# An attention and mixture-of-experts layer: another order of the feed-forward blocks in the loop over heads, a later tanh, output in whole rows, and three edits ahead of the loop

## The chip, the cores and the metric

The kernel runs on one core of a Trainium2 chip. The core has TensorE (matmul, PE in the profile; its weight loads are PEld), VectorE (DVE), ScalarE (ACT), GpSimd (POOL) and SyncE (SP), which issues most of the DMAs, and 16 DMA engines. The metric is the device time of one execution in microseconds, the median of several runs.

## The reference

x is (1, 4096, 256); 16 heads of 16; 8 experts, 2 per token, hidden size 352, and one shared expert.

```python
xn = _layernorm(x, axis=-1)
x = x + attn(xn, Wq, Wk, Wv) + ffn(xn, ...)
# attn: q, k, v = xn @ W.T in 16 heads
energy = jnp.einsum('bqhd,bkhd->bhqk', q, k)
attn = jax.nn.softmax(energy / jnp.sqrt(jnp.float32(D)), axis=-1)      # D = 256
out = jnp.einsum('bhqk,bkhd->bqhd', attn, v).reshape(B, S, D)
# ffn, for each token: the two best of 8 experts, weighted, and a shared one
h = jax.nn.silu((x @ w1 + b1) * (x @ w3 + b3))
y = h @ w2 + b2
```

## The kernel before, in words

**The first 115 us.** x is loaded into `resid`, normalised (VectorE), transposed and projected to q and k (TensorE), which go to memory in two parts (a rounded one and the rest), so that float32 products come out of three cheaper ones. Then v is projected (`value_rows`), 16 pieces, each copied out of its bank by ScalarE (`s_vc` counts the copies). Meanwhile a bound on the exponents is computed and written to `flag_i`; if it is too high, every engine enters a fallback (`If(flag)`), which finds the true row maxima. With these inputs the flag is 0 and the fallback doesn't run. GpSimd sets `v_head` and two rows of `k_stack` to constants in this stage (lines 860 to 869); it waits with that for `s_nr`, the last norms but one.

**The loop over heads.** A head has two sweeps over 32 key tiles, and in each, two score tiles of 128 keys by 1024 queries per key tile: 128 score tiles. For each, TensorE computes the scores (line 645, two matmuls side by side in the array), ScalarE takes the exponential of the 1024 columns (line 852), and TensorE multiplies with `v_head` (line 658, four column groups; eight matmul records for a key tile). Scores go round three buffers of two banks each (`SB = 3`): `next_scores` waits for the exponential three tiles earlier. `next_values` waits for the exponentials of its key tile. Bank 7 collects the output of a sweep, bank 6 (`F_BANK`) serves the feed-forward part.

**Units.** Heads 1 to 14 carry the feed-forward work as well (`mixed_head`): four turns a head, each with 32 score tiles, 16 key tiles and one of the 55 units (16 of the shared expert, 39 of routed tokens, 256 tokens each). A unit has three "up" blocks of 12 matmuls (`up_both`, line 670, one for each piece of the hidden size), and a "down" block of 18 (`down_tile` twice, line 681) for the unit before. Between them: VectorE takes the gate and product out of bank 6 (lines 1176 and 1181), ScalarE takes one tanh over the whole hidden size (line 843, placed `TANH_LAG` exponentials behind a multiple of 32), VectorE makes the hidden values and splits them (`hidden`, `hidden_hi`, `hidden_lo`), and after the down block `keep` empties bank 6. The third up block waits for that (`s_yc`), the first up block of the next unit for the products. The order of everything is the order in the code: each engine runs its own list, and semaphores join them.

**Routed tokens and the end.** GpSimd scatters rows to slots, stores results and gathers them again; `combine` (VectorE) adds them. At the end SyncE stores `resid`. Columns 0 to 239 are complete before the last head and go out at 2066 us in eight DMAs (line 521); the last 16 columns belong to the last head and go out in two times four DMAs, each four behind a sweep of that head (line 525).

Of the kernel before, what the change touches and what calls it, by code (L numbers as in the profile page):

```python
# [6 lines left out]
D = 256  # L7
H = 16
HD = D // H
# [3 lines left out]
P = 128  # L13
EPS = 1e-5
NT = T // P
QC = 512
CH = 256
NCH = T // QC
TPC = QC // P
# [6 lines left out]
ROWS = SROW + NP_  # L26
# [7 lines left out]
QCH = 4  # L34
# [4 lines left out]
SWEEPS = 2 * H  # L39
# [11 lines left out]
SH = T // CH  # L51
# [2 lines left out]
SZ = SA + ST  # L54
PER_HEAD = 4
UNIT_GROUPS = GH // PER_HEAD
TANH_LAG = 1
BL = 32
NB_ = QC // BL
ROW_LOADS = 4  # L60
# [38 lines left out]
def layer_program(nc, x, wqT, wkT, wvT, gT, gate_b, w1, w3, w2, b13, b2, ident, hones, prefix, ones, steps_c, out):  # L99
    f32 = mybir.dt.float32  # L100
    f32r = mybir.dt.float32r
# [6 lines left out]
    ds = bass.ds  # L108

    ctx = ExitStack()  # L110
    with ctx:
# [3 lines left out]
        def sem(name):  # L115
            return ctx.enter_context(nc.semaphore(name))
# [8 lines left out]
        resid = sb("resid", [P, NT, D], f32)  # L125
# [31 lines left out]
        k_stack = sb("k_stack", [P, T], f32r)  # L157
        q_ring = sb("q_ring", [P, 2, 2 * QC], f32r)
        with ExitStack() as fallback:
            q_every = fallback.enter_context(nc.sbuf_tensor("q_every", [P, T], f32r))  # L160
            q_tile = fallback.enter_context(nc.sbuf_tensor("q_tile", [P, P], f32r))
        probs = sb("probs", [P, NPB, 2 * QC], f32)
        v_all = sb("v_all", [P, NT, VE], f32)
        v_head = sb("v_head", [P, NT, VW], f32)
# [43 lines left out]
        def bank(b, n=1):  # L208
            return PS[:, b * QC:(b + n) * QC]
# [23 lines left out]
        s_gcol = sem("s_gcol")  # L233
        s_flag = sem("s_flag")
        s_gload = sem("s_gload")
        s_gq = sem("s_gq")
        s_gs = sem("s_gs")
        s_gr = sem("s_gr")
        s_gt = sem("s_gt")
# [97 lines left out]
        def _(sp):  # L337
# [177 lines left out]
            next_keys(H - 2, 3)  # L515
            next_queries(H - 2, 1)

            sp.wait_ge(s_resid, SH + SWEEPS - 2)
            for c in range(NCH):
                sp.wait_ge(s_used, (c + 1) * TPC)  # L520
                sp.dma_start(out_v[:, c * TPC:(c + 1) * TPC, 0:D - HD], resid[:, c * TPC:(c + 1) * TPC, 0:D - HD]).then_inc(s_out, 16)
            for sweep in range(2):
                sp.wait_ge(s_resid, SH + SWEEPS - 1 + sweep)
                for c in range(sweep * QCH, (sweep + 1) * QCH):
                    sp.dma_start(out_v[:, c * TPC:(c + 1) * TPC, D - HD:D], resid[:, c * TPC:(c + 1) * TPC, D - HD:D]).then_inc(s_out, 16)
            sp.wait_ge(s_out, 2 * 16 * NCH)


        @block.tensor
        def _(pe):  # L530
# [73 lines left out]
            for n in range(5, NT // 2):  # L604
                value_rows(n)

            pe.wait_ge(s_kone, 2)
            pe.wait_ge(s_flag, 1)
            flag = pe.value_load(flag_i[0:1, 0:1], min_val=0, max_val=1)
            with pe.If(flag):  # L610
                pe.wait_ge(s_vc, NT // 2)
                pe.wait_ge(s_qzero, 1)

                with pe.Fori(0, H) as h:
                    pe.wait_ge(s_gload, h * 64 + 64)
                    pe.sem_inc(s_pass, 1)
                    with pe.Fori(0, NT) as t:
                        pe.wait_ge(s_gq, h * NT + t + 1)
                        for half in range(2):
                            for n in range(4):  # L620
                                col = (4 * half + n) * QC
                                last = pe.matmul(bank(4 * half + n), q_tile[0:ROWS, :], k_stack[0:ROWS, col:col + QC],
                                                 start=True, stop=True)
                            last.then_inc(s_gs, 1)
                        pe.wait_ge(s_gr, h * (2 * NT) + (t * 2 + 2))
                        pe.sem_inc(s_pass, 1)
                pe.wait_ge(s_loop, H * NT)
                for t in range(NT):
                    last = pe.transpose(PS[0:H, t * P:(t + 1) * P], nmax[:, t, :], ident_sb[:, :])
                last.then_inc(s_gt, 1)  # L630
                pe.wait_ge(s_shift, NCH)
            pe.wait_ge(s_vc, NT // 2)


            def scores(h, turn, g):
# [112 lines left out]
            def mixed_head(h):  # L748

                for u in range((h - 1) * PER_HEAD, h * PER_HEAD):  # L750
                    next_scores(2)
                    up_both(u, 0)
                    next_scores(2)
                    next_values(2)
                    next_scores(3)
                    next_values(2)
                    next_scores(2)
                    up_both(u, 1)
                    next_scores(3)
                    next_values(2)  # L760
                    next_scores(3)
                    next_values(2)
                    next_scores(3)
                    down_tile(u - 1, 0)
                    down_tile(u - 1, 1)
                    next_scores(3)
                    next_values(2)
                    next_scores(3)
                    next_values(2)
                    next_scores(3)  # L770
                    next_values(2)
                    next_scores(2)
                    up_both(u, 2)
                    next_scores(2)
                    next_values(2)
                    next_scores(1)

            next_scores(SB)
            plain_head(0)
# [79 lines left out]
        @block.gpsimd  # L859
        def _(pool):  # L860
            nc.gpsimd.memset(hones_b[:, :, :], 0.0).then_inc(s_hb, 1)
            pool.wait_ge(s_nr, NCH - 1)
            nc.gpsimd.memset(v_head[:, :, :], 0.0).then_inc(s_ones, 1)
            pool.wait_ge(s_ones, 1)
            for r in range(2):
# [76 lines left out]
        def _(dve):  # L942
# [95 lines left out]
            with dve.If(flag):  # L1038
                dve.wait_ge(s_tr, NCH)
                dve.wait_ge(s_nr, NCH)  # L1040
                V.memset(q_every[SHIFT:SHIFT + NP_, :].bitcast(f32), 0.0).then_inc(s_qzero, 1)
                with dve.Fori(0, H) as h:
                    with dve.Fori(0, NT) as t:
                        dve.wait_ge(s_qzero, 1)
                        dve.wait_ge(s_gload, h * 64 + 64)
                        V.tensor_copy(q_tile[0:ROWS, :], q_every[0:ROWS, ds(t * P, P)].bitcast(f32)).then_inc(s_gq, 1)
                        for half in range(2):
                            dve.wait_ge(s_gs, h * (2 * NT) + t * 2 + (half + 1))
                            V.reduce_max(gmax[:, half:half + 1], bank(4 * half, 4), axis=AX).then_inc(s_gr, 1)
                        dve.wait_ge(s_gr, h * (2 * NT) + t * 2 + 2)  # L1050
                        V.tensor_scalar(nmax[:, ds(t, 1), ds(h, 1)].rearrange("p a b -> p (a b)"), gmax[:, 0:1],
                                        gmax[:, 1:2], -1.0, ALU.max, ALU.mult).then_inc(s_loop, 1)
                        dve.wait_ge(s_loop, h * NT + t + 1)

                dve.wait_ge(s_sst, 16 * NP_)
                dve.wait_ge(s_gt, 1)
                for n in range(NCH):
                    if n:
                        dve.wait_ge(s_gst, 16 * n)
                    V.tensor_copy(spart[0:H, 0, :], PS[0:H, n * QC:(n + 1) * QC]).then_inc(s_gc, 1)  # L1060
                    dve.wait_ge(s_gc, n + 1)
                    V.tensor_tensor(spart[0:H, 1, :], PS[0:H, n * QC:(n + 1) * QC], spart[0:H, 0, :].bitcast(f32), ALU.subtract).then_inc(s_shift, 1)
# [316 lines left out]
```

## Time and profile before

| | |
|---|---|
| median of 3 runs | 2174.36 us (2170.76 to 2174.9) |
| the profiled execution | 2174.9 us, its span 2172.7 us |
| granted TensorE clock, mean | 0.997 |
| PE, ACT, DVE, POOL busy | 2146.7, 2009.4, 800.6, 246.7 us |
| exponentials (line 852) | 2048, busy 1919.8 us |
| score matmuls, value matmuls | 4096 and 8192 records |

The span runs from the first to the last instruction of the core. TensorE's busy time counts modelled ends and says little on how full it is. A line of a timeline names the start, the duration, engine, line, operation and tiles, merges equal instructions that follow one another (x6), and in brackets gives the idle time ahead and what ended it.

### The profile page before, as it was taken

Reading aid. Unit: us, or ns where it says so; the run is one execution under the profiler, and the core shown is the slowest. Engines: PE = TensorE matmul, PEld = TensorE weight load, DVE = VectorE, ACT = ScalarE, POOL = GpSimd, SP = SyncE. Lnnn points to the kernel's source line nnn. Section 1 sums busy time; section 2 is a strip of 40 time slices with the busy share of each in tenths; the row PEclk is TensorE's granted clock in tenths of the full one; section 3 lists DMA queues with packets and bytes.
Section 4 is the critical chain, followed back from the end, with each engine's and each line's share of the span. In section 5 each row is a group of like instructions: output and inputs, shape, how many; then the busy total and the mean of one; then the engine's idle time right before and its main releaser. Section 6 shows DMA issues by size and latency. Waiting matters only on the chain.

```text
span 2172.7 us, 37941 instructions
## 1 busy us (share of the span) xinstructions
PE 2146.7 (99%) x15618; PEld 964.2 (44%) x15618; DVE 800.6 (37%) x1514; ACT 2009.4 (92%) x2209; POOL 246.7 (11%) x242
## 2 busy tenths in 40 slices
PE   8999999999999999999999999999999999999998
PEld 4632344444444444444444444444444444444322
DVE  6321143344344334334334434334334334544200
ACT  4599999999999999999999999999999999999998
POOL 0100465610000000000000000000000002223200
PEclk9999999999999999999999999999999999999999
DMA  7671334332222222213122222313213222332120
GB/s 245 212 283 33 94 120 128 99 90 65 62 78 63 76 56 79 78 54 85 53 72 70 76 64 70 79 50 82 75 51 89 64 71 73 104 99 64 56 78 3
DMA packets 223595, 187.24 MB, mean 86 GB/s; under 512 B 112039, under 2 KB 194558, under 8 KB 223166
## 3 DMA queue, kind: packets, MB, share of 16 engines
q1 hardware_dynamic: 211598, 149.41, 23.7%
q0 software_dynamic: 11824, 35.40, 5.0%
q8 instruction: 123, 2.02, 0.4%
q14 instruction: 50, 0.41, 0.1%
HBM read 130.21 MB, written 54.53 MB: 85 GB/s over the span
## 4 chain that ended last, share of the span: by engine, by line
PE 92%; ACT 7%; DVE 0%; DMA 0%; issue 0%; DVEq 0%
PE PS L658 41%; PE PS L645 29%; PE PS L670 12%; ACT probs L852 7%; PE PS L681 6%; PE PS L551 3%; PE PS L588 1%; PE PS L540 0%; PE PS L561 0%; DMA resid<-in_x 0%; DVE o_t L1151 0%; DVE stats L957 0%; ACT L852 0%; DVE probs L981 0%; ACT hid L843 0%
## 5 line engine op out<-in xcount | busy, mean ns | idle before, releaser
L852 ACT ACTIVATE probs<-PS 128x1024 f32<-128x1024 f32 x2048 | 1919.8, 1080 | 95.4 <-PE PS L645 80.7
L658 PE MATMUL PS<-probs,v_head 128*32 128x512 f32 x8192 | 1002.4, 601 | 1.3 <-ACT probs L852 1.0
L645 PE MATMUL PS<-q_ring,k_stack 50*128 50x512 f32 x4096 | 740.8, 446 | 6.9 <-ACT probs L852 6.2
L645 PEld LDWEIGHTS PS<-q_ring,k_stack 50*128 50x128 f32 x4096 | 332.6, 184 | 626.6 <-ACT probs L852 567.4
L658 PEld LDWEIGHTS PS<-probs,v_head 128*32 128x32 f32 x8192 | 206.6, 108 | 448.2 <-issue 358.5
L1176 DVE TENSOR_SCALAR gate_in<-PS,bias_sb 128x256 f32<-128x256 f32 x165 | 79.6, 482 | 754.7 <-PE PS L670 722.8
L670 PE MATMUL PS<-x_hi,w_hi 128*128 128x256 f32 (+1 forms) x660 | 201.3, 305 | 0.0
L670 PE MATMUL PS<-x_hi,w_lo 128*128 128x256 f32 (+1 forms) x660 | 186.5, 283 | 0.0
L670 PE MATMUL PS<-x_lo,w_hi 128*128 128x256 f32 (+1 forms) x660 | 185.6, 281 | 0.0
L907 POOL DMA_DIRECT2D slot_y<-y_sb x39 | 27.9, 716 | 1285.0 <-DVE y_sb L1244 1251.5
L670 PEld LDWEIGHTS PS<-x_hi,w_hi 128*128 128x128 f32 (+1 forms) x660 | 118.6, 180 | 60.0 <-issue 60.0
L670 PEld LDWEIGHTS PS<-x_lo,w_hi 128*128 128x128 f32 (+1 forms) x660 | 118.5, 180 | 0.0
L670 PEld LDWEIGHTS PS<-x_hi,w_lo 128*128 128x128 f32 (+1 forms) x660 | 118.4, 179 | 0.0
L681 PE MATMUL PS<-w_hi,hid_hi 128*128 128x256 f32 x330 | 99.0, 300 | 0.0
L1244 DVE COPY y_sb<-PS 128x512 f32<-128x512 f32 x39 | 27.0, 692 | 188.6 <-PE PS L681 188.6
L681 PE MATMUL PS<-w_lo,hid_hi 128*128 128x256 f32 x330 | 93.3, 283 | 0.0
L681 PE MATMUL PS<-w_hi,hid_lo 128*128 128x256 f32 x330 | 93.1, 282 | 0.0
L1205 DVE TENSOR_TENSOR w_lo<-w_raw,w_hi 128x1408 fp32r<-128x1408 f32 x55 | 89.4, 1626 | 1.9
L1181 DVE SCALAR_TENSOR_TENSOR prod<-PS,bias_sb,gate_in 128x256 f32<-128x256 f32 x165 | 79.7, 483 | 5.9
L1151 DVE STREAM_TRANSPOSE o_t<-PS 128x512 f32<-128x512 f32 x32 | 22.9, 717 | 154.9 <-PE PS L658 154.8
L900 POOL DMA_INDIRECT slot_x<-y_sb,pos x64 | 71.2, 1113 | 19.1 <-issue 14.2
L681 PEld LDWEIGHTS PS<-w_hi,hid_hi 128*128 128x128 f32 x330 | 62.8, 190 | 13.2 <-issue 13.2
(132 smaller groups left out, 1092.5 us busy)
## 6 DMA issues: line engine op xcount, KB each, us to landing
w_raw<-in_w SPq DMA_DIRECT2D x110, 352.0 KB
k_stack<-qk_parts SPq DMA_DIRECT2D x120, 128.0 KB
w_raw<-in_w SPq DMA_DIRECT2D x55, 256.0 KB
q_ring<-qk_parts SPq DMA_DIRECT2D x384, 32.0 KB
slot_x<-part_a SPq DMA_DIRECT2D x39, 256.0 KB, 2.4
slot_in<-slot_x SPq DMA_DIRECT2D x156, 64.0 KB, 2.4
slot_y<-y_sb POOLq DMA_DIRECT2D x39, 256.0 KB, 2.5
k_stack<-qk_parts SPq DMA_DIRECT2D x136, 64.0 KB
```

The lines of the kernel that those rows point to most:

```text
L551: last = pe.matmul(bank(2 + j), wqk[:, j // DT, dt, (j % DT) * P:(j % DT + 1) * P], cols, start=(dt == 0), stop=(dt == DT - 1))
L645: last = pe.matmul(bank(2 * score_buffer(turn, g) + r), k_stack[rows, kt * P:(kt + 1) * P], q_ring[rows, sweep, i * QC:(i + 1) * QC], star ...
L658: last = pe.matmul(bank(O_BANK)[VW * j:VW * (j + 1), :], v_head[:, kt, :], probs[:, slot, (j % 2) * QC:(j % 2 + 1) * QC], start=(kt == 0), ...
L670: last = pe.matmul(f_half(w)[0:FT[j], :], a[u % 2][:, w, dt, j * P:j * P + FT[j]], b[:, dt * CH:(dt + 1) * CH], start=(n == 0), stop=(n == ...
L681: last = pe.matmul(f_half(t), a[0:rows, j, t * P:(t + 1) * P], b[0:rows, j, :], start=(n == 0), stop=(n == 8))
L852: nc.scalar.activation(probs[:, prob_slot(g), :], bank(2 * score_buffer(h, g), 2), ACT.Exp, scale=ENERGY_SCALE).then_inc(s_exp, 1)
L900: nc.gpsimd.indirect_dma_start(out=slot_x, out_offset=bass.IndirectOffsetOnAxis(ap=pos[:, u * TPU + t, k:k + 1], axis=0), in_=rows[:, t, : ...
L907: nc.gpsimd.dma_start(slot_y[(u - SA) * CH:(u - SA + 1) * CH, :].rearrange("(t p) d -> p t d", p=P), y_sb[:, u % 2, :].rearrange("p (t d) ...
L1176: V.tensor_scalar(gate_in[0:FT[j], :], f_half(0)[0:FT[j], :], bias_sb[0:FT[j], u % 2, j:j + 1], 0.5, ALU.add, ALU.mult).then_inc(s_gin, 1)
L1181: V.scalar_tensor_tensor(prod[u % 2][0:FT[j], j, :], f_half(1)[0:FT[j], :], bias_sb[0:FT[j], u % 2, 3 + j:4 + j], gate_in[0:FT[j], :], ALU ...
L1205: V.tensor_tensor(w13_lo[u % 2][:, :, :, :], w13_raw[:, :, :, :], w13_hi[u % 2][:, :, :, :].bitcast(f32), ALU.subtract).then_inc(s_w13, 1)
L1244: V.tensor_copy(y_sb[:, u % 2, :], bank(F_BANK)).then_inc(s_yc, 1)
```

## The change

Six edits:

- `mixed_head` puts the blocks in another order among scores and values: before each block two score tiles, and behind it twice "three score tiles, two key tiles".
- `TANH_LAG` goes from 1 to 3.
- The output goes out in whole rows: eight DMAs of 256 columns, the first four behind the first sweep of the last head, the others behind the second.
- TensorE waits for the last value copy (`s_vc`) ahead of reading the flag, not behind the branch.
- The fallback has no `q_tile` and no copy into it, and its inner loop over 32 tiles is written out on TensorE.
- GpSimd's first memset of `v_head` doesn't wait for `s_nr`.

```diff
-TANH_LAG = 1
+TANH_LAG = 3
...
-            sp.wait_ge(s_resid, SH + SWEEPS - 2)
             for c in range(NCH):
                 sp.wait_ge(s_used, (c + 1) * TPC)
-                sp.dma_start(out_v[:, c * TPC:(c + 1) * TPC, 0:D - HD], resid[:, c * TPC:(c + 1) * TPC, 0:D - HD]).then_inc(s_out, 16)
-            for sweep in range(2):
-                sp.wait_ge(s_resid, SH + SWEEPS - 1 + sweep)
-                for c in range(sweep * QCH, (sweep + 1) * QCH):
-                    sp.dma_start(out_v[:, c * TPC:(c + 1) * TPC, D - HD:D], resid[:, c * TPC:(c + 1) * TPC, D - HD:D]).then_inc(s_out, 16)
-            sp.wait_ge(s_out, 2 * 16 * NCH)
+                if c in (0, QCH):
+                    sp.wait_ge(s_resid, SH + SWEEPS - 1 + c // QCH)
+                sp.dma_start(out_v[:, c * TPC:(c + 1) * TPC, :], resid[:, c * TPC:(c + 1) * TPC, :]).then_inc(s_out, 16)
+            sp.wait_ge(s_out, 16 * NCH)
...
+            pe.wait_ge(s_vc, NT // 2)
             pe.wait_ge(s_kone, 2)
             pe.wait_ge(s_flag, 1)
             flag = pe.value_load(flag_i[0:1, 0:1], min_val=0, max_val=1)
             with pe.If(flag):
-                pe.wait_ge(s_vc, NT // 2)
...
-                    with pe.Fori(0, NT) as t:
-                        pe.wait_ge(s_gq, h * NT + t + 1)
+                    for t in range(NT):
...
-            pe.wait_ge(s_vc, NT // 2)
...
                     next_scores(2)
                     up_both(u, 0)
-                    next_scores(2)
+                    next_scores(3)
...
-                    next_scores(3)
+                    next_scores(2)
                     down_tile(u - 1, 0)
                     down_tile(u - 1, 1)
                     next_scores(3)
                     next_values(2)
                     next_scores(3)
                     next_values(2)
+                    next_scores(2)
+                    up_both(u, 2)
                     next_scores(3)
                     next_values(2)
-                    next_scores(2)
-                    up_both(u, 2)
-                    next_scores(2)
+                    next_scores(3)
                     next_values(2)
-                    next_scores(1)
...
             nc.gpsimd.memset(hones_b[:, :, :], 0.0).then_inc(s_hb, 1)
-            pool.wait_ge(s_nr, NCH - 1)
             nc.gpsimd.memset(v_head[:, :, :], 0.0).then_inc(s_ones, 1)
```

TensorE in one unit, from the end of the second up block to the first matmul of the down block. A score tile is two matmuls of line 645, x6 are three of them; `PS` is the accumulator memory. Before:

```order
L670 MATMUL PS<-x_hi,w_lo 128x256
L645 MATMUL PS<-q_ring,k_stack 128x512 x6
L658 MATMUL PS<-probs,v_head 32x512 x8
L645 MATMUL PS<-q_ring,k_stack 128x512 x6
L658 MATMUL PS<-probs,v_head 32x512 x8
L645 MATMUL PS<-q_ring,k_stack 128x512 x6
L681 MATMUL PS<-w_hi,hid_hi 128x256
```

The same place after the change (lines 663, 638, 651 and 674 are 670, 645, 658 and 681 of before):

```order
L663 MATMUL PS<-x_hi,w_lo 128x256
L638 MATMUL PS<-q_ring,k_stack 128x512 x6
L651 MATMUL PS<-probs,v_head 32x512 x8
L638 MATMUL PS<-q_ring,k_stack 128x512 x6
L651 MATMUL PS<-probs,v_head 32x512 x8
L638 MATMUL PS<-q_ring,k_stack 128x512 x4
L674 MATMUL PS<-w_hi,hid_hi 128x256
```

The last score group ahead of the down block has two tiles for three. TensorE again, from the end of the third up block over the end of the unit to the end of the first up block and on to the second, which begins with the last row. Of the first up block only its first and last matmul stand here. Before:

```order
L670 MATMUL PS<-x_hi,w_lo 96x256
L645 MATMUL PS<-q_ring,k_stack 128x512 x4
L658 MATMUL PS<-probs,v_head 32x512 x8
L645 MATMUL PS<-q_ring,k_stack 128x512 x6
L670 MATMUL PS<-x_hi,w_hi 128x256
...
L670 MATMUL PS<-x_hi,w_lo 128x256
L645 MATMUL PS<-q_ring,k_stack 128x512 x4
L658 MATMUL PS<-probs,v_head 32x512 x8
L645 MATMUL PS<-q_ring,k_stack 128x512 x6
L658 MATMUL PS<-probs,v_head 32x512 x8
L645 MATMUL PS<-q_ring,k_stack 128x512 x4
L670 MATMUL PS<-x_hi,w_hi 128x256
```

The same place after the change:

```order
L663 MATMUL PS<-x_hi,w_lo 96x256
L638 MATMUL PS<-q_ring,k_stack 128x512 x6
L651 MATMUL PS<-probs,v_head 32x512 x8
L638 MATMUL PS<-q_ring,k_stack 128x512 x6
L651 MATMUL PS<-probs,v_head 32x512 x8
L638 MATMUL PS<-q_ring,k_stack 128x512 x4
L663 MATMUL PS<-x_hi,w_hi 128x256
...
L663 MATMUL PS<-x_hi,w_lo 128x256
L638 MATMUL PS<-q_ring,k_stack 128x512 x6
L651 MATMUL PS<-probs,v_head 32x512 x8
L638 MATMUL PS<-q_ring,k_stack 128x512 x6
```

Behind the first and the third up block the score groups of two tiles have become groups of three, and the third up block stands one "x6, x8" earlier. On ScalarE all exponentials ahead of the first tanh (between them the one exponential of the router, line 850), the tanh, and the 32 up to the next. Before:

```order
L852 ACTIVATE probs<-PS 128x1024 [waits s_scores] x8
L850 ACTIVATE part_a<-part_a 128x256 [waits s_lg_m]
L852 ACTIVATE probs<-PS 128x1024 [waits s_scores] x154
L843 ACTIVATE hid<-prod 128x768 [waits s_prod]
L852 ACTIVATE probs<-PS 128x1024 [waits s_scores] x32
```

After the change (lines 844 and 835 are 852 and 843 of before):

```order
L844 ACTIVATE probs<-PS 128x1024 [waits s_scores] x8
L842 ACTIVATE part_a<-part_a 128x256 [waits s_lg_m]
L844 ACTIVATE probs<-PS 128x1024 [waits s_scores] x156
L835 ACTIVATE hid<-prod 128x768 [waits s_prod]
L844 ACTIVATE probs<-PS 128x1024 [waits s_scores] x32
```

So the tanh stands behind the 162nd before and behind the 164th now. The first score group of two tiles of this unit makes the 164th and 165th.

## Rows read from the trace of the kernel before

**Rows 1.** The page: DMA rate in 40 slices of the span; the chain that ended last.

```profile
GB/s 245 212 283 33 94 120 128 99 90 65 62 78 63 76 56 79 78 54 85 53 72 70 76 64 70 79 50 82 75 51 89 64 71 73 104 99 64 56 78 3
...
PE 92%; ACT 7%; DVE 0%; DMA 0%; issue 0%; DVEq 0%
```

**Rows 2.** Table of windows: start:end, length, busy time of each engine, clock, DMA.

```profile
1014.80:1047.12 32.32, 32.32 (x251) 15.03 (x247) 13.46 (x24) 30.71 (x34) 0.71 (x1) 1.00 0.28 76
```

**Rows 3.** Tanh and exponential by line: shortest/median/longest ns, first and last start.

```profile
L843 ACT ACTIVATE hid<-prod x55: 847/847/851, 270.5 to 2016.4; 128x768 f32<-128x768 f32 x55
...
L852 ACT ACTIVATE probs<-PS x2048: 1012/1027/1649, 116.2 to 2164.0; 128x1024 f32<-128x1024 f32 x187
```

**Rows 4.** Timeline of TensorE in one unit: start us, duration us.

```profile
1014.80 0.96 PE L645 MATMUL PS<-q_ring,k_stack 50*128 50x512 f32 x6
...
1022.60 0.73 PE L645 MATMUL PS<-q_ring,k_stack 50*128 50x512 f32 x4
...
1024.88 0.98 PE L645 MATMUL PS<-q_ring,k_stack 50*128 50x512 f32 x6
1025.79 1.92 PE L658 MATMUL PS<-probs,v_head 128*32 128x512 f32 x16
1027.64 1.19 PE L645 MATMUL PS<-q_ring,k_stack 50*128 50x512 f32 x6
1028.76 1.92 PE L658 MATMUL PS<-probs,v_head 128*32 128x512 f32 x16
```

**Rows 5.** Timeline of the weight loads at two score groups of that unit.

```profile
1028.33 0.19 PEld L645 LDWEIGHTS PS<-q_ring,k_stack 50*128 50x128 f32 x2 [0.39 <-ACT probs L852]
...
1037.31 0.19 PEld L645 LDWEIGHTS PS<-q_ring,k_stack 50*128 50x128 f32 x2 [0.41 <-ACT probs L852]
```

**Rows 6.** Timeline of ScalarE in that unit.

```profile
1014.65 0.85 ACT L843 ACTIVATE hid<-prod 128x768 f32<-128x768 f32 x1
1015.39 4.68 ACT L852 ACTIVATE probs<-PS 128x1024 f32<-128x1024 f32 x5
...
1025.42 8.58 ACT L852 ACTIVATE probs<-PS 128x1024 f32<-128x1024 f32 x9 [0.33 <-PE PS L645]
```

**Rows 7.** Timeline of VectorE: its first work behind a third up block.

```profile
1012.39 0.48 DVE L1176 TENSOR_SCALAR gate_in<-PS,bias_sb 96x256 f32<-96x256 f32 x1 [7.82 <-PE PS L670]
```

**Rows 8.** Lines of the flag, first scores and table load; instruction packets, 106.9 to 108.2.

```profile
L609 PEldq TENSOR_LOAD <-flag_i x1: 486/486/486, 110.2 to 110.2; - x1
L610 PEldq COMPARE_BRANCH  x1: 231/231/231, 111.0 to 111.0; - x1
L409 SPq TENSOR_LOAD <-flag_i x1: 2089/2089/2089, 98.6 to 98.6; - x1
...
114.89 0.96 PE L645 MATMUL PS<-q_ring,k_stack 50*128 50x512 f32 x6 [0.70 <-ACT v_all L829]
114.86 1.28 ACT L852 ACT_TABLE_LOAD   x1
...
q8 instruction: 1, 0.02, 5.2%
```

**Rows 9.** GpSimd's memset, and VectorE's subtractions beside it and ahead of it.

```profile
80.42 7.07 POOL L866 MEMSET k_stack<- 2x4096 f32 x2
...
L991 DVE TENSOR_TENSOR part_a<-PS,part_a x4: 690/692/692, 80.7 to 83.9; 128x512 fp32r<-128x512 f32 x4
...
L991 DVE TENSOR_TENSOR part_a<-PS,part_a x4: 691/692/692, 60.9 to 67.6; 128x512 fp32r<-128x512 f32 x4
```

**Rows 10.** The end: last issue; DMA from 2168.9 to 2172.7; and from 2067.2 to 2080.

```profile
2168.90 2.02 SPq L525 DMA_DIRECT2D out<-resid  x4
...
DMA  0000000002998203997105996008994000000000
q1 hardware_dynamic: 2112, 0.13, 33.6%
...
q1 hardware_dynamic: 4224, 3.93, 96.7%
```

More of the change, by code:

```diff
@@ L160, in layer_program @@
             q_every = fallback.enter_context(nc.sbuf_tensor("q_every", [P, T], f32r))
-            q_tile = fallback.enter_context(nc.sbuf_tensor("q_tile", [P, P], f32r))
         probs = sb("probs", [P, NPB, 2 * QC], f32)
@@ L235, in layer_program @@
         s_gload = sem("s_gload")
-        s_gq = sem("s_gq")
         s_gs = sem("s_gs")
@@ L621, in _ @@
                                 col = (4 * half + n) * QC
-                                last = pe.matmul(bank(4 * half + n), q_tile[0:ROWS, :], k_stack[0:ROWS, col:col + QC],
+                                last = pe.matmul(bank(4 * half + n), q_every[0:ROWS, t * P:(t + 1) * P], k_stack[0:ROWS, col:col + QC],
                                                  start=True, stop=True)
@@ L1043, in _ @@
                     with dve.Fori(0, NT) as t:
-                        dve.wait_ge(s_qzero, 1)
-                        dve.wait_ge(s_gload, h * 64 + 64)
-                        V.tensor_copy(q_tile[0:ROWS, :], q_every[0:ROWS, ds(t * P, P)].bitcast(f32)).then_inc(s_gq, 1)
                         for half in range(2):
```

## The prediction, made before the change was run

> Three letters are used below for the work of TensorE in the loop over heads. **S** is a group of score matmuls; x4 or x6 of them are two or three score tiles, one exponential of ScalarE each. **V** is a group of value matmuls for two key tiles. **F** is a block of the feed-forward unit: an "up" block (three in a unit) or the "down" block (one). A **unit** is one turn of the loop in `mixed_head`: 32 exponentials, 8 V groups, four F blocks, one tanh. There are 55.
>
> **What bounds the kernel now.** I read the page first: the chain that ended last is TensorE for 92% of the span, ScalarE for 7% [rows 1]. Then the table of windows: a unit is 32.3 us long, with ScalarE busy for 30.7 of them and TensorE shown busy throughout at full clock [rows 2]. The tanh starts give the same for all units: (2016.4 - 270.5) / 54 = 32.33 us [rows 3]. So 55 x 32.3 = 1780 us, 82% of the span, are these units, and the question is what fills 32.3 us. "Busy" doesn't tell it, since the ends of matmuls are modelled; starts do. In the timeline of TensorE [rows 4] a V group takes 1.85 us to the next start (1025.79 to 1027.64), an S of x6 0.91 (1024.88 to 1025.79), and an S of x4 with its up block 2.28 (1022.60 to 1024.88). One S of x6 is longer: 1.12 us (1027.64 to 1028.76). The weight loads name the cause: before the third pair of that group, and again at 1037.31, they wait 0.39 and 0.41 us for an exponential [rows 5], and the groups end 0.22 to 0.24 us late. TensorE is therefore the bound, at 31.83 us of work a unit, plus two waits of 0.24 for a score buffer (there are three).
>
> **Why exactly two waits.** After an F block ScalarE has run dry, so it follows TensorE directly. Put the start of the S of x6 behind the block at 0. Its first exponential starts at 0.54 (1024.88 to 1025.42 [rows 4, 6]); exponentials follow one another by (4.68 - 1.03) / 4 = 0.91 and take 1.03 [rows 3, 6]; the third is done at 0.54 + 1.83 + 1.03 = 3.40, and the buffer is seen free some 0.05 later, at 3.45. The next S of x6 starts at 0.91 + 1.85 = 2.76 and needs that buffer for its third pair, 0.45 later, at 3.21: a wait of 0.24. The group after it doesn't wait, since the delay has let ScalarE catch up. And where either of the two S groups is x4, no third pair stands there to wait. So the rule of this loop: each stretch "F, S x6, V, S x6" costs 0.24 us. The unit of before has it twice, behind the second up block and behind the down block; behind the other two up blocks an S of x4 stands.
>
> **The order of the loop (42.9 us slower).** The new unit is four times "S x4, F, S x6, V, S x6, V", as the listings of the change show. The counts are the same: 32 score tiles, 8 V groups, 12 S groups (eight x6, four x4), the same F blocks. So TensorE's own work stays at 31.83 us. But the stretch that waits now stands behind all four blocks: four waits for two, + 2 x 0.24 = 0.48 us.
>
> **The tanh two exponentials later (in the same sum).** In before it stands where it costs almost nothing: it starts at 1014.65 and the next exponential at 1015.39, which could not have started before its scores, 1014.80 + 0.54 = 1015.34 [rows 4, 6]. It falls on the time in which ScalarE waits anyway. Its new place is between the two exponentials of the S of x4 ahead of the first up block. From that group's start: first exponential at 0.54, tanh from 1.45 to 2.19 (0.74 by 1014.65 to 1015.39), second exponential until 3.10, while the scores behind the up block, begun at 2.28, would have let the third start at 2.82. It starts 0.29 late, so the wait in this stretch is 0.24 + 0.29 = 0.53. Together the waits of a unit are 3 x 0.24 + 0.53 = 1.25 us against 0.48; + 0.77 to 0.78, and the unit 33.09 us. Over 55 units: 42.9 us. What VectorE does behind the tanh has time: the down block is 15 score tiles later.
>
> **Who else could wait for the moved blocks.** The third up block comes one "S x6, V" (2.76 us) closer to the down block, and needs the bank that `keep` empties. VectorE works in order, and the piece after that block finds it idle for 7.82 us [rows 7]: everything that the block could wait for was done so long before. Taking away 2.76 leaves 5 us. I count nothing; without that cover the price would be the excess, once a unit.
>
> **The output (4.7 us slower).** Before, only 16 of 256 columns are left for the end: 4 DMAs of 32 KB, the first issued at 2168.90. The window from there has 2112 packets in 33.6% of 16 engines x 3.8 us, 9.7 ns each, and the last slice with traffic ends at 2171.85 (the first begins at 2169.75) [rows 10]. After, these four carry 512 KB each, whole rows, and none of it may leave before the last head is added. The nearest row is the early part of the output: 3.93 MB in 12.8 us, 307 GB/s, engines 97% busy [rows 10]. So 2.10 MB take 6.8 us, from 2169.75 to 2176.6: + 4.7 us. Ends: nothing from below (rival d); from above 6.5, if the 2.10 MB move at 245 GB/s, as in the first slice of the page, where whole rows of x come in [rows 1]. The first half of the rows can leave 60 us before the end, as its thin columns do now, and is hidden.
>
> The Trainium skill ("DMA: Bandwidth & Descriptors", Specifications) asks for 512 B or more in a transfer for full rate. The rows agree: 64 B in 9.7 ns is a third of the rate of 960 B in 47 ns. By that rule alone the merged output is the better one, with less engine time in all; I weigh it below as a rival.
>
> **The wait moved ahead of the branch (1.0 us slower).** TensorE's queue now reads the flag at about 110 us, four microseconds ahead of need: load, two register steps and branch, from 110.2 to 111.2 [rows 8]. The wait for the last value copy, which now stands behind the branch, will stand ahead of it, so these 1.1 us begin at about 114.85, a moment before the first scores of now, and the first scores start at about 116.0 for 114.89. The first exponential can't start before 116.15 in either case, since a table load ends there [rows 8]; that hides 0.7 of them, and 0.5 is left. The loop of the branch not taken is written out, so the jump is longer. No row of before shows a jump that anything waits for. Bounds: 0.5 from below; from above 0.5 + 1.6 (SyncE's load of the same flag took 2.09 us where TensorE's took 0.49 [rows 8]) + 1.1 (one 16 KB instruction packet: 5.2% of 16 engines x 1.3 us [rows 8]) = 3.2. I take 1.0, near the lower end, as TensorE's own load is the nearest row. The Trainium skill ("Runtime: NRT & Kernel Launch", Instruction fetch mechanics) says that a taken branch to a page outside the fetched window has to fetch it first. The trace shows fetches of 16 KB, and no jump that was waited for; by that rule the sum would be about 1 us more, one such fetch.
>
> **The early memset (nothing).** The memsets of GpSimd move from 79 us to the start and nothing waits for them in before. They would now run beside VectorE's first operations. In before a 7 us memset ran beside four subtractions of VectorE at 692 ns, and without it they take 692 too [rows 9]. The fallback with `q_every` doesn't run.
>
> **Sum.** 42.9 + 4.7 + 1.0 = 48.6. The profiled execution has a span of 2172.7 and a time of 2174.9, 0.5 above the median of 2174.36. So 2174.4 + 48.6 = 2223.0 us. Its own range: 0.70 to 0.86 a unit (38.5 to 47.3, two to five hundredths of a us in each wait), 3.5 to 6.5 for the output, 0.5 to 3.2 for the branch: 2217 to 2231.
>
> **Rivals.** (a) The tanh stays hidden, only the two new waits cost: 55 x 0.48 = 26.4, and 26.4 + 5.7 gives 2206.5. For it: ScalarE idles 1.6 us a unit (32.3 - 30.7). Against: the arithmetic of its new place. (b) The other side: with F blocks evenly spread no score waits at all, 31.83 a unit: - 26.4 + 5.7 gives 2153.7, faster. It decides at the third pair behind each block: the chain of 3.45 us would have to be 0.24 shorter. For it: the blocks of before stand in pairs, and ScalarE idles there. Against: both waits of rows 5 stand just where the new order has its pattern. (c) The delay of the tanh isn't absorbed and costs a whole slot of ScalarE: 0.48 + 0.74 = 1.22 a unit, 67.1 + 5.7: 2247. (d) The rows leave as fast as the thin columns, the count of packets and not their size being what costs (4 DMAs of 512 packets each in both): no 4.7, 2218.3. Against: 9.7 ns for 64 B and 47 ns for 960 B.
>
> **How the numbers follow.** Forecast 0.75, (a) 0.10, (b) 0.05, (c) 0.05, (d) 0.05. The range 2206 to 2233 holds the forecast, (a) at its edge and (d), and leaves (b), (c) out. What a measurement can tell from no change is about 0.2%, 4.3 us. Of (b) I give 0.04 to faster and 0.01 to a weaker form within 0.2%, and 0.01 of (a) likewise: faster 0.04, same 0.02, slower 0.94.
>
> **What would show it.** Tanh starts 33.1 us apart. In a unit four S groups of x6 of about 1.2 us for 0.97, each the second behind an F block, the first of them about 1.5. First scores at 116 us. The last DMA issue followed by 7 us of full DMA traffic. It is wrong if the units stay at 32.3 or fall, if TensorE waits for VectorE ahead of the third up block, or if the end grows by under 3 us.

## The result, and the profile after

The changed kernel takes 2228.2 us (2226.07 to 2229.77, 5 runs) against 2174.36 us: ratio 1.0251, 95% interval 1.0236 to 1.0266. The forecast was 2223.0 us with a range of 2206 to 2233. The profiled execution took 2228.5 us with a span of 2226.7, 54.0 us more span than before.

The page of the changed kernel: the busy times, the chain that ended last and the exponentials.

```profile
span 2226.7 us, 37930 instructions
PE 2170.6 (97%) x15614; PEld 963.5 (43%) x15618; DVE 803.2 (36%) x1514; ACT 2015.1 (90%) x2209; POOL 245.1 (11%) x242
...
PE 85%; ACT 11%; issue 3%; DVE 0%; DMA 0%; DVEq 0%
...
L844 ACT ACTIVATE probs<-PS 128x1024 f32<-128x1024 f32 x2048 | 1925.2, 1076 | 137.4 <-PE PS L638 109.7
```

ScalarE's busy time has hardly moved (2015.1 us for 2009.4); TensorE's has grown by 24 us for the same matmuls. In the chain, ScalarE's share has grown from 7% to 11% [rows 1]. The units tell why. First the tanh by its line (shortest/median/longest ns, first and last start), then the window of one unit:

```profile
L835 ACT ACTIVATE hid<-prod x55: 834/836/866, 282.9 to 2067.8; 128x768 f32<-128x768 f32 x55
...
1109.02:1142.04 33.02, 32.76 (x248) 15.00 (x247) 12.84 (x23) 30.82 (x34) 0.71 (x1) 1.00 0.33 96
```

The tanh starts are (2067.8 - 282.9) / 54 = 33.05 us apart, for 32.33 [rows 3]; the window is 33.02 us for 32.32 with the same ScalarE work, 30.8 us [rows 2]. Over 54 distances that is 39.0 us, the largest part of the 54.0.

Now the unit from inside. TensorE's timeline of the changed kernel, from the score group of two tiles ahead of the first up block to the first group behind the down block; start, duration, and how many matmuls:

```profile
1074.55 0.73 PE L638 MATMUL PS<-q_ring,k_stack 50*128 50x512 f32 x4
1076.83 0.73 PE L638 MATMUL PS<-q_ring,k_stack 50*128 50x512 f32 x4
1077.81 0.50 PE L638 MATMUL PS<-q_ring,k_stack 50*128 50x512 f32 x2 [0.25 <-ACT probs L844]
1078.24 1.93 PE L651 MATMUL PS<-probs,v_head 128*32 128x512 f32 x16
1080.10 0.96 PE L638 MATMUL PS<-q_ring,k_stack 50*128 50x512 f32 x6
...
1085.12 0.97 PE L638 MATMUL PS<-q_ring,k_stack 50*128 50x512 f32 x6
1086.02 1.92 PE L651 MATMUL PS<-probs,v_head 128*32 128x512 f32 x16
1087.87 1.20 PE L638 MATMUL PS<-q_ring,k_stack 50*128 50x512 f32 x6
...
1096.62 1.19 PE L638 MATMUL PS<-q_ring,k_stack 50*128 50x512 f32 x6
...
1104.60 1.20 PE L638 MATMUL PS<-q_ring,k_stack 50*128 50x512 f32 x6
```

Behind the second up block, the down block and the third up block the second S of x6 takes 1.20, 1.19 and 1.20 us for 0.97: the wait of 0.23 that stood twice in a unit of before (in the group of 1.19 [rows 4], and at the weight load of 1037.31 [rows 5]) now stands behind each of these. Behind the first up block the wait is in the *first* group: its third pair starts 0.98 us after the group (1077.81 to 1076.83) for 0.45, and then the second group (1080.10) has none. ScalarE's timeline names what it waits for:

```profile
1072.10 4.01 ACT L844 ACTIVATE probs<-PS 128x1024 f32<-128x1024 f32 x4
1076.01 0.84 ACT L835 ACTIVATE hid<-prod 128x768 f32<-128x768 f32 x1
1076.74 8.58 ACT L844 ACTIVATE probs<-PS 128x1024 f32<-128x1024 f32 x9
```

The exponential behind the tanh starts at 1076.74, is done 1.03 later, at 1077.77, and the third pair starts at 1077.81. The value matmuls behind this group start 1.41 us after it (1078.24 to 1076.83) for 0.91, so the group ends 0.50 us late. The waits of a unit are 0.50 + 3 x 0.23 = 1.19 us for 0.47; + 0.72.

The rest of the 54.0 us is at the ends. The start first. TensorE's flag and branch, and its first scores, in the changed kernel:

```profile
L605 PEldq TENSOR_LOAD <-flag_i x1: 1056/1056/1056, 116.8 to 116.8; - x1
L606 PEldq COMPARE_BRANCH  x1: 7276/7276/7276, 118.2 to 118.2; - x1
...
115.69 0.39 PE L583 MATMUL PS<-probs,early 128*128 128x264 f32 x1
125.63 1.65 PE L638 MATMUL PS<-q_ring,k_stack 50*128 50x512 f32 x6 [9.55 <-issue]
```

The branch takes 7.28 us for 0.23 and the load of the flag 1.06 for 0.49 [rows 8]: the first scores start at 125.63 for 114.89, and the first exponential 10.3 us later (126.46 for 116.15). And VectorE at the very start, its timeline in the changed kernel:

```profile
6.52 0.38 DVE L951 BATCH_NORM_AGGREGATE mv<-stats 128x2 f32<-128x6 f32 x4
6.94 2.36 DVE L953 TENSOR_SCALAR ln_t<-mv 128x4 f32<-128x4 f32 x1
```

That tensor_scalar on four columns took 0.17 us before. Last the end: the timeline's last issue, and the DMA from 2219 us to the end of the span, as tenths in 40 slices and as one row of the queue.

```profile
2218.75 3.37 SPq L520 DMA_DIRECT2D out<-resid  x4
...
DMA  0004999999999999999999999999999999940000
...
q1 hardware_dynamic: 2112, 2.10, 82.0%
```

The queue is full for 33 slices, 6.3 us, against 2.1 us of thin columns before [rows 10]; that is 2.10 MB at 333 GB/s. From the last exponential (2213.8) to the end it is 12.9 us for 8.7: + 4.2.

The sum of the difference in span, the profiles' own positions: first exponential + 10.3; from it to the first tanh + 2.1 (156.4 us for 154.4; head 0 accounts for all of it); units + 39.0; from the last tanh to the last exponential - 1.6; end + 4.2: 54.0. Two of these five are not shown to be the change's. Head 0 takes between 117.4 and 119.2 us in the kernels whose first scores are not held up by the branch. The last stretch takes 147.7 us before, but 146.1 in two kernels with the loop of before (e3 and e6 below), as in the changed one.

### The profile page after: what moved, and what is told of

Its sections match the earlier page's. It is cut to its first block, busy times and chain, and to the rows that moved or that the text cites. A ratio compares the mean times of both kernels' runs of the same rounds, so it can differ in the third digit from the quotient of the medians.

```text
span 2226.7 us, 37930 instructions
## 1 busy us (share of the span) xinstructions
PE 2170.6 (97%) x15614; PEld 963.5 (43%) x15618; DVE 803.2 (36%) x1514; ACT 2015.1 (90%) x2209; POOL 245.1 (11%) x242
## 4 chain that ended last, share of the span: by engine, by line
PE 85%; ACT 11%; issue 3%; DVE 0%; DMA 0%; DVEq 0%
PE PS L651 40%; PE PS L638 27%; ACT probs L844 9%; PE PS L663 8%; PE PS L674 6%; PE PS L546 3%; ACT hid L835 2%; PE PS L583 1%; PE PS L535 0%; PE PS L556 0%; DMA resid<-in_x 0%; DVE ln_t L953 0%; DVE o_t L1139 0%; DVE stats L948 0%; DVE probs L972 0%
## 5 line engine op out<-in xcount | busy, mean ns | idle before, releaser
L638 PE MATMUL PS<-q_ring,k_stack 50*128 50x512 f32 x4096 | 767.6, 451 | 30.0 <-ACT probs L844 18.9
```

Of the source, the lines that this page charges most:

```text
L638: last = pe.matmul(bank(2 * score_buffer(turn, g) + r), k_stack[rows, kt * P:(kt + 1) * P], q_ring[rows, sweep, i * QC:(i + 1) * QC], star ...
```

## The experiments

Eleven kernels. Each stands beside the kernel before on the same chip. Where differences are small, I go by the profile. The distance of two tanh in the middle of the loop repeats to some 0.02 us; the first exponential lies between 115.6 and 116.7 us in the kernels that leave the start as it was, and the medians of one kernel repeat to 2 or 3.

**Order alone.** `mixed_head` as in the change, all else as before.

> The kernel before with the new order of mixed_head alone (tanh at its old place). Theory W (waits for a score buffer behind each block): four waits in a unit for two, the tanh starts 32.8 to 32.9 us apart for 32.31 before and 33.05 with the whole change; +27 to +30 us in time. Rival P (the later tanh is what costs, the order is free or gains): 32.3 us or less, no change in time or up to 26 us faster. Rival C (a wait for VectorE ahead of the moved block): waits of VectorE's product or bank copy show ahead of the third up block.

Measured: 2201.74 us, ratio 1.0121 (1.0104 to 1.0138). Its tanh row:

```profile
L842 ACT ACTIVATE hid<-prod x55: 844/847/847, 270.8 to 2047.0; 128x768 f32<-128x768 f32 x55
```

(2047.0 - 270.8) / 54 = 32.89 us. But that mean holds two distances that are unlike the others. Six tanh of ScalarE's timeline, three from the early units and three from the middle of the loop:

```profile
402.26 0.85 ACT L842 ACTIVATE hid<-prod 128x768 f32<-128x768 f32 x1
436.15 0.85 ACT L842 ACTIVATE hid<-prod 128x768 f32<-128x768 f32 x1
472.47 0.85 ACT L842 ACTIVATE hid<-prod 128x768 f32<-128x768 f32 x1
...
1030.17 0.85 ACT L842 ACTIVATE hid<-prod 128x768 f32<-128x768 f32 x1
1062.96 0.85 ACT L842 ACTIVATE hid<-prod 128x768 f32<-128x768 f32 x1
1095.77 0.85 ACT L842 ACTIVATE hid<-prod 128x768 f32<-128x768 f32 x1
```

The distances from 402.26 on are 33.89 and 36.32 us, with a stretch of low clock in the second (0.50 from 446 to 448 us); what disturbed this execution there, the trace doesn't tell. Nearly all others are 32.80, for 32.31 before: + 0.49 a unit. That agrees with the medians, which differ by 26.4 us, as 54 x 0.49 would. There are four waits in a unit: three of 0.23, and one of 0.28 in the stretch with the tanh. TensorE never waits for VectorE ahead of a feed-forward block; all that it waits for of VectorE in the loop is three times the output bank, 1.4 us in the whole run. Theory W holds; that the later tanh alone costs (P) and that VectorE is late (C) are out.

**Tanh alone.**

```diff
-TANH_LAG = 1
+TANH_LAG = 3
```

> The kernel before with TANH_LAG = 3 alone, old order. Following the exponentials as in the prediction: the tanh now stands where ScalarE has no gap to hide it, tanh starts 32.8 to 32.9 us apart, +27 to +30 us, nearly as much as the order alone, while both together cost 0.72 a unit, so the two are not additive. Rival A (ScalarE has idle time enough, the tanh is free anywhere): 32.3 us, no change. Rival S (simple sum with the order's 0.48): 0.25 a unit, +13 us.

Measured: 2199.05 us, ratio 1.0116 (1.0099 to 1.0133).

```profile
L843 ACT ACTIVATE hid<-prod x55: 841/841/845, 270.9 to 2042.8; 128x768 f32<-128x768 f32 x55
```

32.81 us apart, and so is nearly every single one, for 32.31 before: + 0.50. The medians differ by 23.7 us, less than the 27 to 30 expected; the distances are as expected, and from the last tanh to the last exponential this execution takes 3.8 us less than before. Where the 0.50 lies, TensorE's timeline shows, at the group behind the moved tanh:

```profile
1028.33 0.73 PE L645 MATMUL PS<-q_ring,k_stack 50*128 50x512 f32 x4
1029.28 0.49 PE L645 MATMUL PS<-q_ring,k_stack 50*128 50x512 f32 x2 [0.22 <-ACT probs L852]
```

The third pair starts 0.95 after the group for 0.45, as in the changed kernel. Here this wait is a third one beside the two of before. In the changed kernel it takes the place of one of the four that the order makes. So the edits cost 0.49 and 0.50 alone and 0.71 together (33.02 for 32.31), not 0.99; A and S are out.

**Tanh later still, and earlier.** The changed kernel with `TANH_LAG = 5`; the kernel before with `TANH_LAG = 0`. Both expectations come from following the same chain through a unit: scores, 0.54 to the exponential, 0.915 apart, 1.03 and 0.05 to the free buffer.

> The changed kernel with TANH_LAG = 5 for 3. Theory W (the place of the tanh among the exponentials decides, by the chain from scores over exponential to free buffer, worked through for a whole unit): behind the next exponential but two it meets two full S groups in a row, whose waits become 0.31 and 0.69 us, and tanh starts are 33.4 to 33.6 us apart, for 33.05; +20 to +28 us against the changed kernel. Rival L (a later tanh is simply harmless or proportionally late): 33.05 +- 0.05.

> The kernel before with TANH_LAG = 0 for 1, old order. Theory W: the tanh stands one exponential earlier, ahead of the one whose buffer the third pair of the joined S of x6 needs; one new wait of 0.31, tanh starts 32.55 to 32.65 us apart for 32.31; +13 to +18 us. Rival L (an earlier tanh is harmless, only later is worse): 32.31.

Measured: 2253.03 us, ratio 1.0357 (1.0333 to 1.0381), and 2189.98 us, ratio 1.0067 (1.0045 to 1.0088). Tanh by line, lag 5 first; then the two weight loads of lag 5 that wait in its first stretch.

```profile
L835 ACT ACTIVATE hid<-prod x55: 834/836/845, 285.8 to 2095.3; 128x768 f32<-128x768 f32 x55
...
1024.76 0.19 PEld L638 LDWEIGHTS PS<-q_ring,k_stack 50*128 50x128 f32 x2 [0.32 <-ACT probs L844]
1025.67 0.18 PEld L638 LDWEIGHTS PS<-q_ring,k_stack 50*128 50x128 f32 x2 [0.73 <-ACT probs L844]
```

And of lag 0, the tanh by line and the one new wait of its first stretch:

```profile
L843 ACT ACTIVATE hid<-prod x55: 835/835/854, 268.8 to 2030.1; 128x768 f32<-128x768 f32 x55
...
1021.72 0.19 PEld L645 LDWEIGHTS PS<-q_ring,k_stack 50*128 50x128 f32 x2 [0.45 <-ACT probs L852]
```

A weight load of a third pair that doesn't have to wait shows 0.17 here. Both waits of lag 5 are in one and the same group: it starts at 1024.26 and ends 0.95 us late. The group before it, which the expectation names as well, has no wait. The distances are 33.51 us (33.4 to 33.6 expected) and 32.62 (32.55 to 32.65 expected). One exponential earlier costs 0.29 a unit in the old order, two later 0.50, and two more in the new order another 0.46. Harmless elsewhere (L) is out on both sides.

**Output alone.** SyncE's end of the program as in the change.

> The kernel before with the output in whole rows alone. Theory: from the last exponential to the end of the span 12.9 us as with the whole change, for 8.7 before; +4.2 us. Rival (the end of the changed kernel is longer for another reason, such as the load on HBM or a later add): under 2 us more.

Measured: 2179.31 us, ratio 1.0019 (1.001 to 1.0029). From the last exponential to the end 12.9 us for 8.7: + 4.2, all of the difference.

**The branch: both edits, and each alone.** `e4`: the wait ahead of the flag and the fallback written out. `e5`: only the wait moved. `e6`: only the fallback written out.

> The kernel before with TensorE's edits ahead of the loop alone: the wait for the last value copy ahead of the flag, and the fallback loop written out without q_tile. The changed kernel showed a branch instruction of 7.28 us, for 0.23 before. Theory F (an instruction fetch that nothing hides any more): the branch takes 5 to 8 us here too, the first exponential comes 8 us later, and head 0 is about 2 us longer because the clock starts low after the idle time: +8 to +11 us. Rival (the stall came from the early memset or the order): branch of 0.2 us, +1 us.

```diff
+            pe.wait_ge(s_vc, NT // 2)
             pe.wait_ge(s_kone, 2)
...
-            pe.wait_ge(s_vc, NT // 2)
```

> The kernel before with the wait for the last value copy ahead of reading the flag, and the fallback loop left as a loop. If the stall comes from the length of the jump (Theory J: the target lies outside what has been fetched only when the fallback is written out), the branch takes 0.2 to 0.5 us, first scores at 116 us, +0.5 to +2 us. If every taken branch at that moment must fetch (Theory T), the branch takes 5 us or more here too.

```diff
-                    with pe.Fori(0, NT) as t:
+                    for t in range(NT):
```

> The kernel before with the fallback written out and without q_tile, but the wait left behind the branch. Under Theory F the branch is reached at 110 us, nearly 5 us ahead of need, and before the 4 MB store begins: it takes 2 to 4 us if the stall is the fetch alone, and is hidden: 0 us in time. If it takes 7 us here as well, first scores come 3 us late, +3 to +5 us.

And the changed kernel with the big store held back:

```diff
             sp.wait_ge(s_xt, NCH)
+            sp.wait_ge(s_scores, 2)
             sp.dma_start(xnT_rows.rearrange("(t p) n -> p t n", p=P), xnT).then_inc(s_xd, 16)
```

> The changed kernel with the 4 MB store of the transposed rows (xnT_rows) held back until the second score tile is done. In the changed kernel the store's packets filled the DMA engines during the branch. Theory Q (the instruction fetch queues behind the store): branch of 1.5 to 3 us, first exponential 4 to 5 us earlier than in the changed kernel, -4 to -6 us against it, ratio to the kernel before about 1.022. Rival (the fetch itself takes 7 us): branch stays at 7 us.

The branch by its line, of e4 (both), e5 (wait), e6 (written out) and e8 (changed kernel, late store):

```profile
L611 PEldq COMPARE_BRANCH  x1: 7296/7296/7296, 116.4 to 116.4; - x1
```

```profile
L611 PEldq COMPARE_BRANCH  x1: 231/231/231, 116.6 to 116.6; - x1
```

```profile
L610 PEldq COMPARE_BRANCH  x1: 3436/3436/3436, 110.8 to 110.8; - x1
```

```profile
L607 PEldq COMPARE_BRANCH  x1: 3636/3636/3636, 118.2 to 118.2; - x1
```

| kernel | branch, us | first exponential | time, us | ratio |
|---|---|---|---|---|
| before | 0.23 | 116.2 | | |
| e6 written out | 3.44 | 116.0 | 2175.40 | 0.9998 (0.9989 to 1.0008) |
| e5 wait moved | 0.23 | 117.8 | 2177.23 | 1.0002 (0.9992 to 1.0011) |
| e4 both | 7.30 | 124.7 | 2184.27 | 1.0043 (1.0026 to 1.006) |
| changed | 7.28 | 126.5 | 2228.2 | 1.0251 |
| e8 changed, store late | 3.64 | 122.9 | 2224.30 | 1.0219 (1.0202 to 1.0236) |

The jump is dear only when the fallback is written out: 3.4 to 3.6 us for 0.23, so it is the length of the jump (J) and not the branch at that moment (T). Reached at 110.8, nearly 2 us ahead of the first packets of the 4 MB store, it is hidden and the time is unchanged. Reached at 116.4 it takes 7.3 us, with the store running; with the store held back 3.6. So half of the stall comes with the long jump alone, half only with the store. e8 was expected at 1.5 to 3 us for the branch and at 4 to 6 us of gain; it took 3.6 and gained 3.9, so both missed. e5 was expected to have its first scores at 116 us; they start at 117.0.

The instruction packets show where the second half lies. The queues' rows of the changed kernel from 118.2 to 122.9 us, and from 122.9 to 125.5, which is the end of the branch:

```profile
q1 hardware_dynamic: 115, 1.88, 94.9%
...
q1 hardware_dynamic: 47, 0.52, 48.6%
q8 instruction: 1, 0.02, 2.2%
```

For the first 4.7 us of the branch the engines carry the store, 95% busy, and no instruction packet. Then one of 16 KB comes, 4.9 us after the branch began, and takes 0.9 us; the branch ends 1.5 later. In e8, without the store, that packet comes 1.1 us after the branch began, takes 1.2, and the branch ends 1.4 later. In e5, with the short jump, there is no instruction packet between 110 and 126 us. So the long jump brings a fetch, and what the store adds lies ahead of the fetch's packet. The load of the flag is slower beside the store too: 0.49 us without it, 1.06 to 1.09 with it.

What follows the stall may have a price too. Windows of the changed kernel and of the kernel before (start:end, length, PE, PEld, DVE, ACT, POOL busy, granted clock, DMA):

```profile
116.00:126.00 10.00, 0.45 (x3) 0.40 (x4) 0.98 (x3) 1.89 (x2) 0.53 (x1) 0.74 0.81 342
126.00:138.00 12.00, 11.62 (x46) 3.16 (x44) 1.62 (x4) 8.97 (x11) 1.64 (x2) 0.51 0.15 46
```

```profile
119.00:123.00 4.00, 4.00 (x22) 1.12 (x16) 0.00 (x0) 3.67 (x5) 0.00 (x0) 0.59 0.77 328
123.00:127.00 4.00, 4.00 (x30) 1.06 (x28) 2.11 (x6) 3.65 (x5) 1.63 (x2) 0.98 0.48 150
```

After 9.6 us without a matmul, TensorE's granted clock is 0.51 for the next twelve, that is the lower level of 1.2 GHz; before, with gaps of 0.4 to 1.4 us, a low stretch of about four shows (0.59). In e5, behind 2.5 us without a matmul, it is 0.50 from 118 to 122 us and 0.82 from 122 to 126. Head 0 takes 120.3 us from its first exponential to that of head 1 in the changed kernel and 119.4 to 119.5 in the three others with the full stall (e4, e9, e11), for 118.2 before. In the kernels without it this time lies between 117.4 and 119.2, so a price of the low clock of about one us is likely and not shown.

**Memset alone.** The wait for `s_nr` ahead of the memset of `v_head` taken away.

> The kernel before with the early memset alone. In the changed kernel one tensor_scalar of VectorE on 128 x 4 elements took 2.36 us for 0.17 and ended at 9.30, when GpSimd's memset of k_stack ended (9.26). Theory L (that operation can't run beside the memset): the same here, first transposes of TensorE 2.2 us later, +2 us. Rival (chance, a late DMA): 0.17 us and no change.

Measured: 2178.11 us, ratio 1.0004 (0.9994 to 1.0013). GpSimd (x2: two memsets of 3.51 us) and VectorE in its timelines:

```profile
2.19 7.07 POOL L865 MEMSET k_stack<- 2x4096 f32 x2
```

```profile
5.60 0.41 DVE L956 BATCH_NORM_STATS2 stats<-resid 128x6 f32<-128x256 f32 x1
6.04 0.38 DVE L959 BATCH_NORM_AGGREGATE mv<-stats 128x2 f32<-128x6 f32 x4
6.46 2.83 DVE L961 TENSOR_SCALAR ln_t<-mv 128x4 f32<-128x4 f32 x1
```

The second memset ends at 9.26. The statistics beside the two take their usual time; the tensor_scalar takes 2.83 us for 0.17, and ends at 9.29, with the memset. In all five kernels with the early memset it ends at 9.29 or 9.30, whether it began at 6.46 or at 6.94, so it is the end of the memset that sets it and no late DMA. The first matmul comes at 12.17 for 9.47 and the first exponential at 119.2 for 116.2. In the median only some 2 us of that can be there, and the interval reaches from a gain of 1 to a loss of 3: the mechanism is shown, its price in time is not. The Trainium skill ("GPSIMD Engine Reference", Specifications) says that GpSimd shares VectorE's SBUF interfaces, and that it collides with VectorE instructions in a two-port mode or with two SBUF inputs. The trace agrees in that some operations are held and others not. The tensor_scalar has one tensor as input, so by that rule its mode decides, which no trace here shows; that it works in SBUF alone can't be the reason, as the statistics do that too.

**All but the loop.** The changed kernel with the old order and `TANH_LAG = 1`.

> The changed kernel with the old order of mixed_head and TANH_LAG = 1: what is left is the output in whole rows, TensorE's edits ahead of the loop and the early memset. If the parts add up, 53.3 us of the whole less 39 us of the units: +13 to +16 us against the kernel before, tanh starts 32.31 to 32.40 us apart, first exponential at 126 to 127 us. Rival (the early parts hide behind each other, since the late start of the first matmul also moves the branch behind more of the 4 MB store or away from it): +9 us or less.

Measured: 2192.29 us, ratio 1.0074 (1.0057 to 1.0092): + 16 us by the ratio of the fast runs, 18 by the medians. Tanh starts 32.35 us apart, first exponential at 127.5, for 126 to 127 expected. The parts outside the loop add up (8.9, 4.2, and 2 to 3 for the later first matmul make 15 to 16) and don't hide one another.

No kernel here beats the one before. Whether other places for the groups of two and for the tanh would, no run shows.

## Why the prediction was right, and where it was wrong

- **The bound**: TensorE's 31.83 us plus waits for a score buffer. Right. Window and waits of the changed unit give 33.02 - 1.19 = 31.83.
- **The order, + 0.48 a unit**: right. Alone it costs 0.49, with waits of 0.23 and one of 0.28; in the changed kernel three of the four waits stand as forecast, at 0.23 each.
- **The tanh, + 0.29**: the size is near (0.50 for 0.53 in that stretch), the place is wrong. The prediction put the wait into the second S of x6; it is in the first, whose third pair needs the buffer of the exponential that the tanh pushed back. The step that failed is that the prediction followed the late third exponential to the next group and didn't ask what the second one, equally late, releases. Its own numbers have the answer: the second exponential is done at 2.19 + 1.03 = 3.22 and its buffer free at 3.27, while the third pair could start at 2.28 + 0.45 = 2.73, a wait of 0.54. TensorE then runs 0.5 us later and the second group doesn't wait. That both ways give nearly the same sum was not foreseen. With the waits at 0.23 for 0.24 the unit gained 0.72 for 0.78: 39.0 us over 54 distances, for 42.9 over 55 units. The 0.29 also holds only in the new order, on top of a wait that is there anyway; alone the tanh costs 0.50 (e2).
- **The output, + 4.7**: 4.2 in both kernels that have it. Right; e3 shows it alone. The rows went out at 333 GB/s, for the 307 of the estimate.
- **The wait ahead of the branch, + 1.0, at most 3.2**: wrong. Alone it is 8.6 us at the first exponential (124.7 for 116.2 in e4) and 8.9 us in the medians. The failing step is the bound from above: one packet of 1.1 us was taken as the whole price of a fetch. The packet does take 0.9 to 1.2 us, but 1.1 us pass ahead of it and 1.4 behind it (e8), and it was not asked what else the DMA engines carry at that moment. The runs give 3.2 to 3.4 us for the long jump by itself (e6, e8), and 3.6 to 3.9 more behind the 4 MB store. The move of the wait without the long jump, which was the 0.5 of the sum, is 1.7 us at the first exponential in e5, 0.6 of it the slower load of the flag. The Trainium skill ("Runtime: NRT & Kernel Launch", Instruction fetch mechanics) names a fetch behind a taken branch whose target lies outside the fetched window. The trace agrees: one instruction packet in each long jump. The prediction gave that 1 us, and the runs show over 3.
- **The early memset, nothing**: wrong. The rows chosen as cover were subtractions that read PSUM and SBUF, and these don't collide. The operation that does, the tensor_scalar on the variances, stands between 6.4 and 54.2 us in before, ahead of the memsets at 79 us, and the memsets were moved to its first one. It moves the first matmul by 2 to 2.7 us; what it costs in the end stayed below what e7 can tell.
- **VectorE behind the moved block, nothing**: right. No run showed TensorE waiting for it.
- **Rivals**: (a) tanh hidden, out by e2; (b) no waits with even spacing, out by e1; (c) a whole slot for the tanh, out here, though e9 shows nearly that (1.18 a unit) for another place; (d) rows as fast as thin columns, out by e3. The prediction also says that it weighs whole rows coming out better than thin columns; none of its rivals is that, and e3 puts it out too.

The time came out 5.2 us above the forecast, and the span's difference 5.4 above the sum: 11.4 more up to the first exponential of head 1 (10.3 + 2.1 for 1.0), 3.9 less in the units, 0.5 less in the output, and 1.6 less between the last tanh and the last exponential, which kernels with the loop of before show as well. The range held it by luck in part: the miss at the start alone gives 2223 + 11.4 = 2234 us, outside the range of 2233, and the miss in the units, of the other sign, brought it back. Most of the time is not luck: the units are 39.0 of the 54.0, inside the 38.5 to 47.3 that the prediction gave them.

## What to carry to other kernels

With few buffers between two engines the order of groups decides where waits fall, even if all counts stay the same: follow one buffer round (produce, consume, free) against the next use, from the point where the consumer runs dry. An extra operation on the consumer costs nothing in a gap of its cycle, and little where a wait stands behind it anyway (0.05 us a turn in e1). Here one place earlier cost 0.29 us a turn and two places later 0.50, for an operation that takes 0.74 us of the consumer's time. A branch is cheap only as long as its queue reaches it ahead of need: before putting a wait in front of one, see how long the jump is, and which transfer fills the DMA engines at that time.

## What the runs showed of the hardware that was not expected

- A taken branch of TensorE over a loop took 0.23 us; over the same loop written out (256 matmuls) 3.44 us, and 7.3 us while a 4 MB store ran. The one instruction packet of 16 KB in it took 0.9 to 1.2 us and came 1.1 us after the branch began, 4.9 us with the store.
- After 9.6 us without a matmul TensorE's granted clock was 0.51 over the next 12 us; after 2.5 us without one it was 0.50 in a window of 4 us.
- A tensor_scalar of 128 x 4 elements in SBUF waited for the end of GpSimd's memset (2.83 us for 0.17), while statistics, and subtractions that read PSUM, ran beside one unhindered.
- Two changes that cost 0.49 and 0.50 us a turn cost 0.71 together: the wait that the one makes takes the place of one that the other makes.
